# Late key rows by scatters and column scans, one-hots and first key expansion in one stage, edge-pass messages in PSUM

### What is the reference?

```python
src, dst = edge_index[0], edge_index[1]
gate = silu(edge_attr @ F1W + F1b) @ F2W + F2b            # 200000 x 40 -> 48
gate = gate + (emb[atom_z[src]] * (emb[atom_z[dst]] @ adapt)).sum(-1, keepdims=True)
cw = where(distances < 6, 0.5 * (cos(pi * distances / 6) + 1), 0)
msg = gate * h[dst] * (cw * node_mult[dst])[:, None]
h = ln(h + segment_sum(msg, src, N) / segment_sum(node_mult[dst], src, N)[:, None], gn, bn)
for i in range(4):
    Q, K = ln(h @ Wq[i], ...), ln(h @ Wk[i], ...)
    score = (Q[src] * K[dst]).sum(-1) + 0.1 * (edge_attr * Q[src][:, :40]).sum(-1) + logm[dst]
    alpha = segment_softmax(score, src)
    h = ln(h + leaky(concat([h, segment_sum(alpha * (h[dst] @ Wm[i]), src)]) @ Wu[i]), ...)
...
```

### What was edited?

Three parts are changed together. In the key stage only the first EARLY = 1088 columns are gathered. The last LATE = 476 columns start from a zero-filled table; the first edge of each node is given the node's record by 49 scatters, between the two halves of the gathers, and 17 chunks of 28 columns are then loaded, scanned along the columns by VectorE (each column keeps the record of the one before while `dst` stays the same) and stored. The count of edges of each node, which the scatters need, is taken before the sort. In the edge pass `gate`, `val` and `rest` lie in PSUM and ScalarE's copy of `gate` is left out. The lane gathers are spread over three stages (17, 20 and 77 chunks of four tiles), and the one-hots are made in one loop with the first layer's key expansion; the layer loop is turned accordingly. The branch for unsorted edges is not taken with these inputs.

```diff
+LATE = 14 * C
+EARLY = J - LATE
+EARLY_PAIRS = EARLY // (2 * C)
+SW = 28
+SK = LATE // SW
...
+EARLY_A, EARLY_B = 17, 37
...
+            gather(nc, init[:], k.table0, gidx[:, EARLY - 1:EARLY]).then_inc(s_init, 16)
+
+            def spread_nodes():
+                pool.wait_ge(s_begin, 1)
+                pool.wait_ge(s_nodes, 16)
+                pool.wait_ge(s_empty, 16 * 51)
+                for t in range(NT):
+                    scatter(nc, k.fill_k, begin[:, t:t + 1], nodes[:, t, :], P * LATE - 1).then_inc(s_put_late, 16)
+
             pool_gathers(nc, pool, gidx, staged, [r[:, :, RBF:] for r in rows], TAB0, k.table0, s_staged, s_rows,
-                         [[(s_stored[b], 16)] for b in range(2)], s_turn)
+                         [[(s_stored[b], 16)] for b in range(2)], s_turn, EARLY_PAIRS, 8, spread_nodes)
...
+            with sp.Fori(0, 51) as n:
+                sp.dma_start(k.fill_k.rearrange("(p j) w -> p (j w)", p=P)[:, bass.ds(n * (LATE * TAB0 // 51), LATE * TAB0 // 51)], zeros[:, 0:LATE * TAB0 // 51]).then_inc(s_empty, 16)
+            raw_late = k.raw.rearrange("(p j) w -> p j w", p=P)[:, EARLY:J, :]
+            attr_late = i["edge_attr_40"][0:rows_full * J].rearrange("(p j) w -> p j w", j=J)[:, EARLY:J, :]
+            for r in (slice(0, EVEN), slice(EVEN, rows_full)):
+                sp.dma_start(raw_late[r, :, 0:RBF], attr_late[r]).then_inc(s_copied, 16)
+            sp.wait_ge(s_tail, 32)
+            sp.dma_start(raw_late[rows_full:P, :, 0:RBF], k.tail_attr[EARLY:J].rearrange("(p j) w -> p j w", p=1)).then_inc(s_copied, 16)
...
+            sp.wait_ge(s_flat, 32)
+            sp.dma_start(nodes, k.table0.rearrange("(p t) w -> p t w", p=P)).then_inc(s_nodes, 16)
...
+            fill_late = k.fill_k.rearrange("(p j) w -> p j w", p=P)
+
+            def load_late(m):
+                sp.dma_start(late[m % 3][:, :, 0:TAB0], fill_late[:, m * SW:(m + 1) * SW, :]).then_inc(s_fin[m % 3], 16)
+
+            sp.wait_ge(s_put_late, 16 * NT)
+            sp.wait_ge(s_clear, 1)
+            load_late(0)
+            load_late(1)
+            for m in range(SK):
+                sp.wait_ge(s_scan, m + 1)
+                sp.dma_start(raw_late[:, m * SW:(m + 1) * SW, RBF:], late[m % 3]).then_inc(s_kept[m % 3], 16)
+                if m + 2 < SK:
+                    if m >= 1:
+                        sp.wait_ge(s_kept[(m + 2) % 3], 16 * ((m + 2) // 3))
+                    load_late(m + 2)
+            for b in range(3):
+                sp.wait_ge(s_kept[b], 16 * len(range(b, SK, 3)))
+            sp.wait_ge(s_copied, 48)
...
+            ch.done(v.memset(k.count[0][:], 0.0))
+            n0 = ch.n
+            with dve.Fori(0, CHUNKS) as t:
+                ch.n, ch.base = n0, t * 2
+                for b in range(2):
+                    here = bass.ds((t * 2 + b) * HC, HC)
+                    v.tensor_tensor(lane_hot[b], bc(loc[1][:, here], P), rows_of(numbers, HC), ALU.is_equal)
+                    v.tensor_tensor(block_hot[b], bc(blk[1][:, here], NT), rows_of(numbers[:, 0:NT], HC), ALU.is_equal).then_inc(s_lanes[b], 1)
+                for b in range(2):
+                    dve.wait_ge(s_cnt, t * 2 + b + 1)
+                    ch.done(v.tensor_tensor(k.count[0][:], k.count[0][:], hist[b][:, 0:NT], ALU.add))
+            ch.n, ch.base = n0 + 2 * CHUNKS, 0
+            ch.done(v.tensor_tensor_scan(cum[:], k.ones[:, 0:NT], k.count[0][:], 0.0, ALU.mult, ALU.add))
+            ch.done(v.tensor_copy(tot_n[:], cum[:, NT - 1:NT]))
+            dve.sem_inc(s_sum, 1)
+            dve.wait_ge(s_pre, 1)
+            ch.done(v.tensor_copy(lead[:], hist[0][:, 2 * P:2 * P + 1]))
...
+            ch.done(v.tensor_scalar(skip[:], k.count[0][:], 0.0, None, ALU.is_equal))
+            ch.done(v.scalar_tensor_tensor(out=begin[:], in0=skip[:], scalar=float(SKIP), in1=cum[:], op0=ALU.mult, op1=ALU.add))
+            dve.sem_inc(s_begin, 1)
...
-                    ch.done(v.tensor_tensor(under, rows_of(level[0:UT, :], P // 2), bc(k.iota[0:UT, half], KB), ALU.is_le))
-                    ch.done(v.tensor_tensor(under, under, rows_of(jump[0:UT, :], P // 2), ALU.mult))
+                    ch.done(v.tensor_tensor(under, rows_of(level[0:UT, :], P // 2), bc(numbers[0:UT, half], KB), ALU.is_le))
+                    ch.done(v.tensor_tensor(under, under, rows_of(small[0:UT, 320:320 + KB], P // 2), ALU.mult))
...
-            ch.step(v.tensor_copy(numbers, k.iota[:]))
-            ch.done(v.memset(k.count[0][:], 0.0))
-            n0 = ch.n
-            with dve.Fori(0, CHUNKS) as t:
-                ch.n, ch.base = n0, t * 2
-                for b in range(2):
-                    here = bass.ds((t * 2 + b) * HC, HC)
-                    v.tensor_tensor(lane_hot[b], bc(loc[1][:, here], P), rows_of(numbers, HC), ALU.is_equal)
-                    v.tensor_tensor(block_hot[b], bc(blk[1][:, here], NT), rows_of(numbers[:, 0:NT], HC), ALU.is_equal).then_inc(s_lanes[b], 1)
-                for b in range(2):
-                    dve.wait_ge(s_cnt, t * 2 + b + 1)
-                    ch.done(v.tensor_tensor(k.count[0][:], k.count[0][:], hist[b][:, 0:NT], ALU.add))
-            ch.n, ch.base = n0 + 2 * CHUNKS, 0
+            ch.step(v.memset(late[0][:, :, TAB0 + 4:], 0.0))
+            dve.wait_ge(s_put_late, 16 * NT)
+            ch.step(v.memset(late[1][:, :, TAB0 + 4:], 0.0))
+            ch.done(v.memset(late[2][:, :, TAB0 + 4:], 0.0))
+            dve.sem_inc(s_clear, 1)
+            dve.wait_ge(s_init, 16)
+            for m in range(SK):
+                here = slice(EARLY + m * SW, EARLY + (m + 1) * SW)
+                dve.wait_ge(s_fin[m % 3], 16 * (m // 3 + 1))
+                if m >= 3:
+                    dve.wait_ge(s_kept[m % 3], 16 * (m // 3))
+                for c, col in enumerate((weight, loc[0], loc[1], blk[1])):
+                    ch.step(v.tensor_copy(late[m % 3][:, :, TAB0 + c], col[:, here]))
+                before = init[:] if m == 0 else late[(m - 1) % 3][:, SW - 1, 0:TAB0]
+                ch.wait()
+                if m > 0:
+                    dve.wait_ge(s_scan, m)
+                scan_columns(nc, late[m % 3][:, :, 0:TAB0], same[:, m * SW:(m + 1) * SW], late[m % 3][:, :, 0:TAB0], before, TAB0).then_inc(s_scan, 1)
+            dve.wait_ge(s_scan, SK)
...
+    runs = [(1, pairs - 1)] if between is None else [(1, stop), (stop, pairs - 1)]
+    for begin, end in runs:
+        if begin == stop:
+            between()
+        with pool.Fori(begin, end) as t:
+            for b in range(2):
+                chunk(t * 2 + b, b, t, False)
...
-        gate = [ph.sb(f"gate{b}", [P, COL, F]) for b in two]
-        val, rest = ph.sb("val", [P, COL, RW]), ph.sb("rest", [P, COL, RW])
+        scaled = ph.sb("scaled", [P, COL, F])
...
+        numbers_and_near = ph.ps("numbers", [P, 512])
+        numbers, faded = numbers_and_near[:, 0:P], numbers_and_near[:, P:P + COL]
+        val = ph.ps("val", [P, 512])[:, 0:COL * RW].rearrange("p (c w) -> p c w", w=RW)
+        gate_and_rest = ph.ps("gate", [P, 512])
+        gate = gate_and_rest[:, 0:COL * F].rearrange("p (c f) -> p c f", f=F)
+        rest = gate_and_rest[:, 0:COL * RW].rearrange("p (c w) -> p c w", w=RW)
...
-                if live(n, 2):
-                    act.wait_ge(s_2, n - 1)
-                    a(gate[p][:], ps_2[:, 0:COL * F].rearrange("p (c f) -> p c f", f=F), ACT.Copy).then_inc(s_2c, 1)
...
-                    ch.step(v.tensor_copy(k.sloc[:, bass.ds(n * COL, COL)], r[:, :, SL]))
...
-                    ch.done(v.tensor_scalar(cw[o][:], cw[o][:], 1.0, None, ALU.add))
-                    ch.step(v.tensor_tensor(cw[o][:], cw[o][:], near[o][:], ALU.mult))
-                    dve.wait_ge(s_2c, n)
-                    ch.done(v.tensor_tensor(gate[o][:], gate[o][:], bc(wgt[:], F), ALU.add))
-                    ch.step(v.tensor_tensor(cw[o][:], cw[o][:], r[:, :, MU], ALU.mult))
-                    ch.step(v.tensor_tensor(gate[o][:], gate[o][:], r[:, :, X:X + F], ALU.mult))
+                    ch.done(v.scalar_tensor_tensor(out=cw[o][:], in0=cw[o][:], scalar=1.0, in1=near[o][:], op0=ALU.add, op1=ALU.mult))
+                    ch.step(v.tensor_tensor(faded, cw[o][:], r[:, :, MU], ALU.mult))
+                    dve.wait_ge(s_2, n)
+                    v.tensor_tensor(gate, ps_2[:, 0:COL * F].rearrange("p (c f) -> p c f", f=F), bc(wgt[:], F), ALU.add).then_inc(s_2c, 1)
+                    ch.wait()
+                    ch.step(v.tensor_tensor(scaled[:], r[:, :, X:X + F], bc(faded, F), ALU.mult))
                     after(dve, s_seg, n - 2)
                     after(dve, s_hsk[o], (halves(s, t) - (p == 0)) * 16)
                     dve.sem_inc(s_dve_turn, 1)
                     ch.step(v.tensor_tensor(hot_s8[o], bc(r[:, :, SL], P), rows_of(numbers, COL), ALU.is_equal, saturate=False))
                     ch.done(v.tensor_copy(val[:, :, F], r[:, :, MU]))
```

(232 more changed lines are left out.)

221 lines of the change are left out of this document (111 added, 110 removed).

### What did one profiled run look like?

The page is one execution under the profiler, slowest core; times in us unless marked ns, Lnnn a source line. Parts: engine busy times, 40 slices in busy tenths (PEclk is TensorE's granted clock), DMA queues, the critical chain, the costliest instruction groups (busy, mean ns, idle before and its releaser), DMA issues. The chain is left out here.

```text
span 15880.9 us, 387212 instructions
## 1 busy us (share of the span) xinstructions
PE 8773.5 (55%) x112803; PEld 7285.1 (46%) x112803; DVE 11264.9 (71%) x28016; ACT 5196.8 (33%) x15610; POOL 8967.8 (56%) x11086
## 2 busy tenths in 40 slices
PE   2011015555543479957995799489926666544342
PEld 1011003333331168846884788478814444343332
DVE  6986017787866669976997799779845544369788
ACT  0000002222220036624662466246613333323222
POOL 6787777777766434413441344144437777637365
PEclk9855555666665599969996999699957778785765
DMA  3523346666672276627662766276612222162543
GB/s 110 196 77 103 103 100 112 114 115 115 115 93 52 39 252 177 176 57 254 176 176 71 240 176 176 87 226 176 161 36 64 67 64 64 48 209 77 141 126 57
DMA packets 1458768, 1976.72 MB, mean 124 GB/s; under 512 B 412088, under 2 KB 1125944, under 8 KB 1451645
## 3 DMA queue, kind: packets, MB, share of 16 engines
q1 hardware_dynamic: 1073394, 1326.44, 26.6%
q0 software_dynamic: 309216, 511.82, 19.0%
q10 hardware_dynamic: 75960, 136.18, 2.7%
HBM read 1245.76 MB, written 614.07 MB: 117 GB/s over the span
## 5 line engine op out<-in xcount | busy, mean ns | idle before, releaser
L684 POOL DMA_INDIRECT attend_rows<-key_rows,attend_fetch_now x1824 | 1754.7, 962 | 2024.0 <-PE attend_seg L1820 1696.8
L1864 ACT ACTIVATE attend_hot<-attend_lane_hot,attend_share 128x128 f32<-128x128 fp8e4 x7296 | 2228.6, 388 | 1238.0 <-DVE attend_share L1887 967.8
L684 POOL DMA_INDIRECT edges_rows<-raw,edges_perm_now x1824 | 1856.6, 1018 | 636.8 <-issue 624.5
L684 POOL DMA_INDIRECT keys_rows<-table,keys_staged x1564 | 1653.3, 1057 | 470.9 <-issue 470.9
L1820 PE MATMUL attend_seg<-attend_rows,attend_hot 128*128 128x49 f32 x14592 | 1809.4, 278 | 136.1 <-ACT parts_layer L1868 62.3
L1820 PEld LDWEIGHTS attend_seg<-attend_rows,attend_hot 128*128 128x128 f32 x14592 | 1725.7, 194 | 228.8 <-issue 228.3
L684 POOL DMA_INDIRECT mlp_xin<-table,mlp_staged x1564 | 1514.7, 968 | 472.7 <-issue 469.5
L1807 PE MATMUL attend_qx<-attend_table,attend_oht 128*128 128x90 bf16 x21888 | 1087.9, 207 | 72.1 <-DMA attend_oht<-src_hots 70.8
L1904 DVE TENSOR_REDUCE attend_mraw<-attend_top 128x2 f32<-128x1024 f32 x912 | 1110.6, 1218 | 8.4 <-PE attend_top L1840 8.3
L1631 POOL COPY expand_table<-k 128x156 bf16 x912 | 291.3, 319 | 1355.2 <-issue 663.1
L684 POOL DMA_INDIRECT tally_rows<-rows_by_source,tally_origin_now x912 | 883.6, 969 | 299.6 <-issue 234.1
(11 more groups left out here) (545 smaller groups left out, 22544.6 us busy)
## 6 DMA issues: line engine op xcount, KB each, us to landing
key_rows<-expand_out SPq DMA_DIRECT2D x304, 624.0 KB
attend_ea<-edge_attrs SPq DMA_DIRECT2D x912, 160.0 KB
attend_table<-q SPq DMA_DIRECT2D x1832, 67.5 KB
expand_oht<-dst_hots SPq DMA_DIRECT2D x304, 384.0 KB, 3.9
attend_oht<-src_hots SPq DMA_DIRECT2D x912, 128.0 KB
attend_lane_hot<-src_hots_by_edge SPq DMA_DIRECT2D x912, 128.0 KB
raw<-keys_rows ACTq DMA_DIRECT2D x46, 2176.0 KB
rows_by_source<-spread_out SPq DMA_DIRECT2D x152, 576.0 KB, 4.8
```

The costliest lines, as they stand in the source:

```text
L684: return nc.gpsimd.indirect_dma_start(out=out, out_offset=None, in_=table, in_offset=bass.IndirectOffsetOnAxis(ap=index, axis=0))
L1864: ins = nc.scalar.activation(hot[p][:, u, c, :], lane_hot8[r][:, u, c, :], ACT.Copy, scale=share[p][:, u, c:c + 1])
```

### How long did it take before?

| | |
|---|---|
| time, median of 3 runs | 15879.01 us (15866.77 to 15881.79) |
| profiled execution: time, span | 15882.66 us, 15880.9 us |
| mean granted TensorE clock | 0.748 of full speed |
| busy over the span: VectorE, GpSimd, TensorE, ScalarE | 11264.9, 8967.8, 8773.5, 5196.8 us |
| key gathers of GpSimd, first to last start | 121.8 to 2262.7 us |
| bitonic compares of VectorE in the key stage | 477.2 to 1003.9 us |
| gathers of destination lanes, first to last start | 4817.4 to 5428.4 us |
| first `expand`, first matmul to last eviction | 5575.7 to 5828.6 us |

### What happened to the run time?

The edit saved 4.7% of the run time.

The changed kernel takes 15138.65 us (median of 4 runs, 15121.8 to 15150.84) against 15880.4 us before: ratio 0.9533, 95% interval 0.9516 to 0.9550, 742 us less. The profiled execution took 15135.44 us with a span of 15133.7 us; the mean granted TensorE clock is 0.766 (0.748 before).

A forecast was written before the change was run, and what follows sets the result against it. The prediction took GpSimd's gathers to bound each of the three touched stages, which follow each other, so savings add: 15879 - 410 (key stage) - 100 (edge pass) - 160 (one-hots, tables, first expansion) = about 15210 us, range 15000 to 15440.

The forecast's parts named there:

- wait for the count of 50 us: Key stage: GpSimd perhaps waits 50 us for the count of edges, part of its expected end near 1740 us.
- the first mis-sized term: Key stage: 17 chunks of scans at 21 us, 360 us, ending it near 1860 instead of 2270 us, -410 us.
- Late rows in pieces of 324 bytes: Key stage, condition for a slower kernel: thousands of small pieces make each of 17 chunks take 45 us, keeping the stage's length.
- The other condition of a slower kernel: Joint loop: 10 us for each of 114 chunks, 1140 instead of 600 us; total then about 16160 us; slower 0.03.
- one-hot part: One-hots, tables and first expansion: 1015 us before, 855 us after with a joint loop of 600 us, -160 us.
- The room of 180 us: Edge pass: gathers' difference, 1.02 against 0.92 us where VectorE idles; half to two thirds expected back, -100 us.
- The sums: One-hot part: sums and norm with 68 gathers take about 130 us.
- the tables: One-hot part: tables with 80 gathers take 125 us.
- The sum of the steps: Whole kernel: key stage -410, edge pass -100, one-hots, tables and first expansion -160 us, from 15879 to about 15210 us.

### Why the time fell, and where the forecast was off

The main cause is the shorter key stage. The edge pass began at 1804.0 us instead of 2275.7 us, 472 of the 742 us, and with the new key stage alone the kernel took 15418.77 us against 15839.74 us before on the same chip, -421 us. One-hots, tables and first expansion in one flow brought 196 us, the edge pass 71 us. Some 20 of these 71 us may be the chip: with the new key stage and the old edge pass the pass was already 22 us shorter (2519.7 us to the first lane gather, 2541.7 us before), in a trace from another chip.

- *The key stage was bound by GpSimd's gathers, at 1.37 us for each of 1564 columns, and stages add up.* Right. 1088 gathers and 49 scatters were done at about 1642 us instead of 2264 us, and the later stages moved forward with the end of this one. GpSimd was expected to end at 1740 us: the scatters took 64 us of 75, no wait for the count of 50 us came, and a gather took 1.33 us.
- *The last 476 columns come from scans of 21 us a chunk, 360 us in all, and VectorE ends the stage near 1860 us.* The mechanism was right, the size was off: 16.6 us a chunk, scans from 1507 to 1789 us, stage end at 1804 us, so -472 us where -410 us was forecast. This is the first mis-sized term. A scan of 28 columns is recorded with 0.281 us, but the next scan starts before it is over: the time from one to the next is 0.200 us for 28 columns, at the low end of the 0.20 to 0.25 us that were estimated. With 34 chunks of 14 columns in place of 17 of 28, at unchanged gathers and bytes, the stage ended 172 us later, which shows that the scans set its end and that their price is mostly per instruction. The Trainium skill says the same of small operations in "VectorE: DVE Perf Modes", section "The TRN2 errata": operations of VectorE that read SBUF pay a fixed extra cost per instruction. The trace agrees as to a fixed part, with about 0.12 us of a scan's 0.200 us left if the columns go to zero; that SBUF is its reason no run here shows.
- *Late rows in pieces of 324 bytes might make a chunk last 45 us.* This did not come: VectorE waited 12.3 us in total for their loads. The other condition of a slower kernel, 10 us for each of the joint loop's 114 chunks, did not come either: the loop took 570 us, 5.0 us a chunk.
- *With VectorE's two-operand work out of SBUF, GpSimd gets 100 us of gather time back, and the pass becomes as much shorter.* The gather time came, the step from it to the pass failed. GpSimd's gathers took 1754.7 us in all instead of 1856.6 us, 102 us less, but the pass became only 71 us shorter, and the new place of the messages had next to no part in that. With `gate`, `val` and `rest` back in SBUF and the same instructions the kernel took 0.9535 of the time before, against 0.9533 with them in PSUM, and the pass 2413.8 us from first to last gather, against 2399.5 to 2410.4 us in three kernels with PSUM. PSUM did take the mean gather from 0.991 to 0.962 us, 53 us in all. Yet GpSimd idled 50 us more between its gathers, and VectorE was busy 62 us more in 2300 us, since its casts of 128x400 take 0.575 us from PSUM and 0.37 and 0.40 us from SBUF. Why GpSimd idled more is open: the profile shows nothing waited for in 642.1 of the 659.5 us. What did shorten the pass, by 56 us, was the changed list of instructions with the messages in SBUF (2469.7 to 2413.8 us); the gathers became 47 us shorter with it (mean 1.017 to 0.991 us). That list leaves out ScalarE's copy of `gate`, so one operand of VectorE's addition comes from PSUM there too, and whether that operand or the fewer instructions count was not tried. The room of 180 us was also read too large: 0.92 us was the mean over the gathers and GpSimd's short copies, while a gather beside an idle VectorE took 0.947 us (320 gathers in 302.9 us), which leaves 130 us. The Trainium skill describes the coupling in "SBUF — State Buffer", section "SBUF: two separate sides": VectorE and GpSimd take turns on one pair of ports, and instructions of VectorE with two SBUF inputs can hold it against a GpSimd operation that reads SBUF. The gathers' means agree with it (0.962 against 0.991 us); the time of the pass does not follow.
- *The one-hot part goes from 1015 to 855 us, with a joint loop of 600 us bound by VectorE, the lane gathers and a slow TensorE clock.* Right in kind, a little low: -196 us against -160 us, as the part took 1030.3 us before and 834.4 us after, up to the attention's first reduction. The sums took 115 us and the tables 130 us, as forecast within 15 us, and the joint loop 570 us (first to last eviction 4518.0 to 5088.3 us). Its last lane gather started at 4921.8 us, so the gathers did not bound it, and VectorE was busy 447.97 of 585 us. Of the three bounds it was TensorE at half clock, busy 532.63 of 585 us, or 1.17 us for each of the 456 tiles; the 39.8 us for which it waited for VectorE's compares came on top.

The sum of the steps was 670 us and 742 us were measured: the terms that were too small (key stage 62 us, one-hot part 36 us) outweigh the one that was too large (edge pass, 29 us). That the sum came out near the measured time is in part luck, as these errors have opposite signs.

### What carries over to other kernels?

When a stage is bound by one engine's gathers and another engine idles at its end, ask which rows repeat: scattering each distinct row once and spreading it by scans moved 476 of 1564 columns to VectorE and cut the stage by 472 us, until the scans became its end. Price many small instructions by the time from one start to the next, not by the recorded duration, and make them wide: half the width cost 172 us. A faster gather need not make a faster pass (53 us of gather time came back as 50 us of idle time); measure the pass, not the instruction.

### What did the runs show of the hardware that was not expected?

- In the joint loop TensorE was busy 532.63 of 585 us and the granted clock stayed at 0.50 (1.2 GHz), with 456 broadcasts from one row (0.60 us each) between 5472 small matmuls. In the first expansion of the kernel before it was busy 166.63 of 260 us, without the broadcasts, at a clock of 0.92.
- With the messages in SBUF TensorE's granted clock in the edge pass was 0.52 (2300 us from 1850 us) against 0.63 with them in PSUM, and its matmuls were busy 1356 against 1249 us, while the pass took 2413.8 against 2410.4 us: its length did not follow TensorE's clock.
- VectorE's casts of 128x400 to bf16 take 0.575 us with the source in PSUM and 0.37 us in SBUF, so moving operands to PSUM has a price on VectorE itself.
